# Last attention head: the reciprocals moved between the first additions of the output projection

### What is the reference?

```python
def _L0_attn_ref(x, Wq, Wk, Wv, Wo):
    q, k, v = ...                      # (x @ W).reshape(B, T, H, Dh)
    scores = jnp.einsum('bthd,bshd->bhts', q, k)
    scores = scores * mask             # tril of ones: masked scores are 0, not -inf
    attn = jax.nn.softmax(scores / T ** 0.5, axis=-1)
    out = jnp.einsum('bhts,bshd->bthd', attn, v).reshape(B, T, H * Dh)
    return out @ Wo
...
x = x + _L0_attn_ref(_layernorm(x, axis=-1), L0_attn_Wq, L0_attn_Wk, L0_attn_Wv, L0_attn_Wo)
x = x + _L0_ffn_ref(_layernorm(x, axis=-1), L0_ffn_w13, L0_ffn_w2, L0_ffn_norm_w)
```

### What does the change do?

In the last head, the first half's two reciprocals leave steps 8 and 10: the first is taken after step 11, ahead of `high_low`, the second after `head_pv` of the second half, and `head_out` of the first half follows. The second half's two reciprocals and its `head_out` move in between the additions of the output projection, behind additions 2, 4 and 5. On TensorE the last `sums` stand behind the 15 heads of tile 3 instead of ahead of them. No arithmetic changes.

```diff
@@ -697,8 +697,8 @@
                 ins.then_inc(p_wo, 1)
 
         output(2, 0, DC - 1)
+        output(3, 0, DC - 1)
         sums(H - 1, 1)
-        output(3, 0, DC - 1)
         for n, (tc, e) in enumerate(WO):
             output(n, DC - 1 if n < 4 else 0, DC)
             if tc >= 2 and n + 1 == WO_DONE[tc]:
@@ -1003,18 +1003,17 @@
                     head_out(h - 1, 1)
                 elif k == 4:
                     head_pv(h, 0)
-                elif k == 8:
+                elif k == 8 and h < H - 1:
                     head_recip(h, 0, 0)
-                elif k == 10:
+                elif k == 10 and h < H - 1:
                     head_recip(h, 0, 1)
                 elif k == 11:
                     if h == H - 1:
-                        head_out(h, 0)
+                        head_recip(h, 0, 0)
                     high_low(h)
         head_pv(H - 1, 1)
-        head_recip(H - 1, 1, 0)
-        head_recip(H - 1, 1, 1)
-        head_out(H - 1, 1)
+        head_recip(H - 1, 0, 1)
+        head_out(H - 1, 0)
 
         def evac_t2(tc):
             xq3 = xqfm[:, (tc // 4) * 8192:(tc // 4) * 8192 + 8192].rearrange("p (c w) -> p c w", w=512)
@@ -1053,6 +1052,11 @@
             v.wait_ge(d_xr[tc % 3], 16 * (tc // 3 + 1))
             v.tensor_tensor(x1[:, e * 512:e * 512 + 512], bank(wo_bank(n)),
                             x1[:, e * 512:e * 512 + 512], op=ADD).then_inc(v_wo, 1)
+
+            if n in (2, 4):
+                head_recip(H - 1, 1, n // 2 - 1)
+            elif n == 5:
+                head_out(H - 1, 1)
             if n - 1 in WO_SCALE:
                 round_row(WO_SCALE.index(n - 1))
             if n in WO_SCALE:
```

### What did one profiled run look like?

The page is one execution under the profiler, slowest core; times in us unless marked ns, Lnnn a source line. Parts: engine busy times, 40 slices in busy tenths (PEclk is TensorE's granted clock), DMA queues, the critical chain, the costliest instruction groups (busy, mean ns, idle before and its releaser), DMA issues.

```text
span 1791.5 us, 26220 instructions; the slowest of 8 cores (1790.3 to 1791.5 us)
## 1 busy us (share of the span) xinstructions
PE 1771.1 (99%) x8844; PEld 827.2 (46%) x8844; DVE 800.7 (45%) x1273; ACT 401.1 (22%) x596; POOL 440.7 (25%) x483
## 2 busy tenths in 40 slices
PE   8999999999999999999999999999999999999999
PEld 4454444444444444444444444444444444444444
DVE  4734444444444467778722222222232358771001
ACT  3543333333333334321211111111111110000000
POOL 2023444344434446500022222222222211000000
PEclk9999999999999999999999999999999999999999
DMA  9831115111411144583364444575444528589321
GB/s 232 244 51 24 29 30 79 24 28 25 72 24 25 24 77 89 101 206 142 89 100 71 74 82 81 85 121 84 82 71 71 82 46 132 148 138 161 93 79 47
DMA packets 27200, 155.03 MB, mean 87 GB/s; under 512 B 3264, under 2 KB 3520, under 8 KB 12480
## 3 DMA queue, kind: packets, MB, share of 16 engines
q0 software_dynamic: 14832, 118.53, 38.6%
q1 hardware_dynamic: 12096, 34.30, 5.8%
q10 hardware_dynamic: 144, 0.52, 0.1%
HBM read 239.36 MB, written 16.78 MB: 143 GB/s over the span
## 4 chain that ended last, share of the span: by engine, by line
PE 93%; DVE 2%; DMA 1%; ACT 1%; DVEq 1%; issue 1%; POOL 0%; ACTq 0%; POOLq 0%
PE PS L738 33%; PE PS L537 19%; PE PS L773 17%; PE PS L528 10%; PE PS L694 5%; PE PS L663 3%; PE PS L632 2%; PE PS L634 2%; DMA xin<-xt 1%; ACT xhat L815 1%; PE PS L595 1%; PE PS L577 0%; PE PS L679 0%; PE PS L578 0%; DVEq L909 0%
## 5 line engine op out<-in xcount | busy, mean ns | idle before, releaser
L738 PE MATMUL PS<-xqfm,slab 128*128 128x512 bf16 x2816 | 608.9, 379 | 0.9 <-DVE xqfm L1024 0.9
L738 PEld LDWEIGHTS PS<-xqfm,slab 128*128 128x128 bf16 x2816 | 275.3, 98 | 332.6 <-issue 2.0
L537 PE MATMUL PS<-lnx,wqk 128*128 128x512 bf16 x1536 | 352.6, 379 | 1.2 <-ACT vt L795 1.2
L773 PE MATMUL PS<-w2s,arena 128*128 128x512 bf16 x1408 | 304.6, 379 | 0.2 <-DVE sbc L1130 0.2
L1083 DVE TENSOR_TENSOR ut<-PS,rt 128x512 f32<-128x512 f32 x88 | 60.8, 691 | 409.5 <-PE PS L738 409.5
L528 PE MATMUL PS<-wv_sb,lnx 128*128 128x512 bf16 x1024 | 235.0, 379 | 1.8 <-DMA wv_sb<-wv 1.8
L537 PEld LDWEIGHTS PS<-lnx,wqk 128*128 128x128 bf16 x1536 | 149.3, 98 | 172.4 <-issue 1.7
L478 POOL TENSOR_TENSOR sqacc<-sqacc,sq 128x512 f32<-128x512 f32 x86 | 108.3, 1259 | 464.5 <-ACT sq L857 464.5
L773 PEld LDWEIGHTS PS<-w2s,arena 128*128 128x128 bf16 x1408 | 137.8, 98 | 166.7 <-issue 1.4
L418 POOL TENSOR_TENSOR csum<-csum,eb 128x512 f32<-128x512 f32 (+3 forms) x112 | 120.9, 1080 | 234.0 <-ACT eb L836 232.5
L836 ACT ACTIVATE eb<-PS 128x1024 bf16<-128x1024 f32 x192 | 154.5, 807 | 51.4 <-DVE PS L986 44.4
(11 more groups left out here) (118 smaller groups left out, 1215.4 us busy)
## 6 DMA issues: line engine op xcount, KB each, us to landing
slab<-w POOLq DMA_DIRECT2D x44, 1024.0 KB, 9.4
w2s<-w POOLq DMA_DIRECT2D x16, 1408.0 KB, 20.4
wqk<-wqk POOLq DMA_DIRECT2D x16, 1024.0 KB, 10.4
xin<-xt POOLq DMA_DIRECT2D x15, 1024.0 KB, 25.8
wo<-wo POOLq DMA_DIRECT2D x4, 2048.0 KB, 15.7
x1s<-xt SPq DMA_DIRECT2D x8, 1024.0 KB, 5.5
x1sp<-x1s SPq DMA_DIRECT2D x8, 1024.0 KB, 4.1
ot<-x1sp SPq DMA_DIRECT2D x32, 256.0 KB, 7.6
```

The source lines that it names most:

```text
L537: ins = t.matmul(bank(pb), wqk[a % 2][:, w0 + c * 128:w0 + c * 128 + 128], lnx[:, c * T + b * 512:c * T + b * 512 + 512], start=(c == 0), ...
L738: ins = t.matmul(bank(b0 + x), slab[fb % 4][:, x * D + c * 128:x * D + c * 128 + 128], xqfm[:, hf * 8192 + c * 512:hf * 8192 + c * 512 + 512],
L773: ins = t.matmul(bank(b), arena[:, f * TQ + hf * 512 + j * 128:f * TQ + hf * 512 + j * 128 + 128], w2s[slot][:, (f % 11) * 512:(f % 11) * ...
```

### How fast was the old version?

| | |
|---|---|
| time, median of 3 runs | 1792.5 us (1792.34 to 1792.58) |
| profiled execution: time | 1793.26 us |
| profiled execution: span of the slowest core | 1791.5 us (cores 1790.3 to 1791.5) |
| mean granted clock of TensorE | 0.999 to 1.000 |
| busy: TensorE, VectorE, ScalarE, GpSimd | 99%, 45%, 22%, 25% of the span |
| chain that ended last: TensorE, VectorE, DMA | 93%, 2%, 1% |
| output projection (line 694) | 482 matmuls, 107.0 us busy |
| reciprocals (line 968) | 64, 112.5 us busy, 1758 ns each |

### Did it help?

The kernel needs nearly the same time, 0.17% less.

The changed kernel takes 1790.1 us against 1793.0 us (medians of 20 runs each); the ratio is 0.9983 with a 95% interval of 0.9976 to 0.9991, so 3.0 us were won, 1.6 to 4.3 us by the interval.

What follows compares the result with a forecast made beforehand. TensorE was taken to bound the kernel where the change acts: 5.2 us removed, about 0.6 us of waits added, and of 4.6 us about 3.1 left after a transfer wait, giving 1789.4 us, 8 in 10 between 1787.8 and 1791.2.

Steps and rivals of the forecast that it cites:

- The ledger of TensorE's stalls: TensorE's lost times at the end of the attention, summed as removable if the clock stays up: 1.9 + 1.8 + 0.2 + 1.3 = 5.2 us.
- the idle 1.90 us in the steps: Last head's steps, at 753.02 us: TensorE idles while VectorE's reciprocal holds up the mask; 1.9 us counted as removed.
- the 1.8 us at the lower clock: Behind that idle time, 15 matmuls take 5.08 us instead of 3.26 at granted clock 0.50; 1.8 us counted as removed.
- The new waits: Short TensorE waits the change adds, for the multiply and for the projection's first addition: about 0.6 us.
- The landing of the last quarter of the output weights: Projection's seventh tile cannot begin before 769.0 us, so TensorE waits some 1.4 us; of 4.6 us about 3.1 remain.
- The way to a slower kernel: VectorE's 4.3 us of moved work delays the first rows' rounding past its spare 2.7 us: 1794.1 us; slower: chance 0.04.
- The lower clock behind the wait for the transfer: If TensorE's wait for the last weight quarter lowers the clock again, 1.8 us of the remaining gain go too.

### Why was the prediction right, and where its reasons were not?

**The main cause.** The change won 3.0 us because VectorE's work ahead of the first addition of the projection became shorter, and because TensorE's order let it use that. Tile 4 of the projection waits for this addition (it takes tile 0's bank). Before, the second half's two reciprocals (3.59 us) and its multiply (0.69 us) stood ahead of it; now they follow additions 2, 4 and 5. Measured on each core from the two 128x384 matmuls of line 663 in the last head, tile 4 starts 3.5 us earlier (15.63 to 12.1 us) on all cores. No part does it alone: with only the second half's work moved, tile 4 came 0.8 us earlier, since TensorE was then late; with only the first half's moved, 0.1 us later, and the kernel was 2.0 us slower; with both moved but the sums left ahead of tile 3, 2.5 us earlier; with the first half's reciprocals left in the steps and the rest changed, 2.8 us earlier on four cores and 1.1 us on the four whose clock fell. The order of the sums alone was not run.

Of the 4.3 us that were moved, 3.5 us were won. One cost was in nobody's sum: VectorE's last three additions to the column sums (line 942), which stand ahead of the first addition of the projection, became longer. They take 1.28 us together in the kernel before and 2.14 us in the changed one, here on the slowest core of each (the last row merges two, of 0.62 and 0.54 us):

```profile
752.06 0.56 DVE L942 SCALAR_TENSOR_TENSOR csum<-eb,csum 128x384 f32<-128x384 bf16 x1
...
753.05 0.42 DVE L942 SCALAR_TENSOR_TENSOR csum<-eb,csum 128x256 f32<-128x256 bf16 x1
...
755.42 0.29 DVE L942 SCALAR_TENSOR_TENSOR csum<-eb,csum 128x128 f32<-128x128 bf16 x1
...
750.45 0.99 DVE L942 SCALAR_TENSOR_TENSOR csum<-eb,csum 128x384 f32<-128x384 bf16 x1
...
751.88 1.29 DVE L942 SCALAR_TENSOR_TENSOR csum<-eb,csum 128x256 f32<-128x256 bf16 x2
```

The three other kernels that have the first half's reciprocals out of the steps show 2.1 us as well, and the two that have them in the steps 1.3 us. Why these additions become longer was not tested.

**The forecast of 1789.4 us, a small gain within 0.2%, held** (1790.1 us measured, ratio 0.9983). Its sum did not come about as it was written, and that it came out so near is in part luck: it had tile 4 1.1 us too early, and took off 1.4 us for a wait that five of eight cores did not have.

**The ledger of TensorE's stalls was the wrong step.** The prediction counted the idle 1.90 us in the steps and the 1.8 us at the lower clock as time that comes back. The trace of the kernel before speaks against this on its other cores. TensorE in the kernel before on core 0, from the timeline, with the VectorE work that stands ahead of the first addition:

```profile
753.98 3.40 PE L694 MATMUL PS<-wo,att 128*128 128x512 bf16 x15
759.25 0.38 PE L577 MATMUL PS<-zhi,onesb 128*128 128x512 bf16 x1 [1.88 <-DVE pvu L961]
...
760.00 3.59 DVE L968 RECIPROCAL rz<-PS 128x256 f32<-128x256 f32 x2 [0.90 <-PE PS L578]
763.68 0.69 DVE L975 TENSOR_TENSOR att<-pvu,rz 128x512 bf16<-128x512 f32 x1
764.29 0.68 DVE L1054 TENSOR_TENSOR x1s<-PS,x1s 128x512 f32<-128x512 f32 x1
...
765.23 2.10 PE L694 MATMUL PS<-wo,att 128*128 128x512 bf16 x9 [1.28 <-DVE x1s L1054]
```

This core had the same stall of 1.90 us and kept its full clock: its 15 matmuls take 3.40 us, not the 5.08 us of the slowest core, and it then waits 1.88 us for VectorE instead of 0.19. Tile 4 starts 15.63 us behind those 128x384 matmuls on both. The low clock, worth 1.7 us between these cores, was paid for by a wait that was there anyway. With the first half's reciprocals alone moved, the same shows from the other side: the stall of 1.90 us and the low clock ahead of the sums were gone, and tile 4 waited 3.11 us.

**The new waits were put too low.** The prediction added 0.6 us. The changed kernel shows 0.84 us in the steps, 0.52 us for the multiply and 0.47 us for the first addition, 1.83 us together; the prediction left out 0.40 us that had stood at the first of these places before. Tile 4 was forecast 4.6 us earlier and came 3.5 us earlier. With the measured waits the ledger closes on the slowest core of before: 1.90 + 0.40 + 1.7 + 0.19 + 1.28 = 5.5 us went, 1.83 us came, and the difference, 3.6 us, is near the 3.5 us measured. As an account afterwards it holds; as a forecast it failed, since the new waits depend on what the other engines still have to do, and the 0.6 us were put down without adding that up.

**The landing of the last quarter of the output weights was there, but small.** The prediction had TensorE wait 1.4 us for it, down to 3.1 us of gain (its own 4.6 less 1.4 make 3.2), and this brought the sum back to about the right size. In the trace three cores of eight wait 0.18, 0.85 and 0.98 us. With half of that transfer left out, no core waited, and the kernel's ratio was again 0.9983, with an interval of about 1.6 us to either side. The landing moves between the cores of the two kernels by 3 us, measured from the same matmuls (16.9 to 19.9 us), so one core's landing of before was no bound to calculate with to a tenth.

**The way to a slower kernel did not open.** VectorE's 4.3 us of moved work did not delay the first rows' rounding: its margin before the transposes is 2.55 us on the slowest core and 2.17 us on core 3, against 2.65 us before. The lower clock behind the wait for the transfer was named as a risk as well: the granted clock of the changed kernel is 1.00 on all cores in this stage.

**What stays open.** Tile 4 is 3.5 us earlier and the kernel 3.0 us faster. Some 0.1 us goes to a later wait of the feed-forward part for VectorE (1.06 us against 0.92). The three cores that waited for the last quarter of the weights have the three longest spans of the profiled execution (1787.9 to 1788.2 us, the others 1786.4 to 1787.6), so part of the rest may be this wait; it is smaller than the interval of the ratio, and no run shows it.

### What carries over to other kernels?

Before adding up the idle times of the engine that bounds a kernel, find the engine that ends the last of them, and sum that engine's work between two fixed points: a stall or a slow clock that was followed by a wait for VectorE gave little or nothing back here. Compare the cores of one trace: here half of them lacked the low clock and reached the next tile at the same distance. Work that nobody needs soon is best taken off the queue of the engine that the next stage waits for, but only together with an order of the waiting engine that can make use of it.

### What did the runs show of the hardware that had not been expected?

Behind the same idle time, TensorE's clock falls on some cores and not on others. In the kernel before, after 1.90 us of idling between short groups of matmuls, the granted clock went to 0.50 (1.2 of 2.4 GHz) on four cores and stayed at 1.00 on four; the run with the first half's reciprocals put back showed four and four again, and the one with only the second half's part moved five and three. Behind 3.11 us it fell on six of eight, and the 128 matmuls that followed took up to 30.62 us instead of 27.79. After the changed kernel's waits of 0.84, 0.52 and 0.47 us it fell on none, nor after the waits of 0.84 and 1.57 us that stand ahead of the last sums when the first half's reciprocals are moved and the sums are not (two runs, 16 cores).

The Trainium skill, "TensorE: Matmul & The Clock Gate", in the section "Part 1: The HAM clock gate", calls the number of slowed matmuls at the start of a kernel "run-variable": the same kernel shows different counts. No run here looks at the start of a kernel. The traces here show a spread of that kind in the middle of one, between the cores of one execution: on the cores that fell, the loss behind the 3.11 us wait was 1.3 to 2.8 us.

A low clock can also be free: 5.08 instead of 3.40 us for 15 matmuls cost the kernel before nothing, and 8.32 instead of 6.63 us for 30 cost 1.7 us with the first half's reciprocals put back, where TensorE was last.
